# A graph layer's edge sort: three f32 record fields replaced by seven bf16 pieces

## The edit

The two node numbers are each split in a high part (a multiple of 64) and a low part (below 64), and the weight in three bf16 pieces whose sum is the f32 weight. The seven pieces are made once, for all edges, ahead of the first group. The one-hots (`in_slot`, `in_tile`, `in_bin`) and the record are bf16; the numbers that are compared with are held as full bf16 tensors, so that both inputs of a comparison have step one in their innermost dimension. One operation on 128x1792 elements makes all seven fields of a chunk, where three operations on 128x256 made three. The matmul of `reorder` is bf16 with 224 columns, read from the record with a step of eight elements, instead of f32 with 96 contiguous ones. `read_list` adds the pieces up in f32.

```diff
-    FIELDS = 3
+    FIELDS = 7
+    LOW = 64
...
+        piece = sb("piece", [P, FIELDS, COLS], BF16)
+        bin_b = sb("bin_b", [P, COLS], BF16)
+        bin_no = sb("bin_no", [P, BINS, GE], BF16)
+        tile_of = sb("tile_of", [P, GT, CH], BF16)
+        in_bin = sb("in_bin", [P, BINS, GE], BF16)
...
+        in_tile = sb("in_tile", [P, GT, CH], BF16)
+        record = [sb(f"record{k}", [P, FIELDS, GT, CH], BF16) for k in range(2)]
+        in_slot = [sb(f"in_slot{k}", [P, CH, P], BF16) for k in range(2)]
+        place_b = sb("place_b", [P, GE], BF16)
...
-                    last = pe.matmul(in_order, in_slot[k % 2][:, c, :], record[k % 2][:, c, :, :].rearrange("p f t -> p (f t)"),
+                    last = pe.matmul(in_order, in_slot[k % 2][:, c, :], record[k % 2][:, :, :, c],
...
-                dve.tensor_tensor(in_bin[:, :, :], edges_of(bin_f, g).unsqueeze(1).to_broadcast([P, BINS, GE]),
-                                  iota[:, 0:BINS].unsqueeze(2).to_broadcast([P, BINS, GE]), ALU.is_equal)
+                dve.tensor_tensor(in_bin[:, :, :], edges_of(bin_b, g).unsqueeze(1).to_broadcast([P, BINS, GE]),
+                                  bin_no[:, :, :], ALU.is_equal)
...
+                dve.tensor_copy(place_b[:, :], place_i[:, 1, :])
...
-                dve.tensor_tensor(in_tile[:, :, :], place_i[:, 1, own].unsqueeze(2).to_broadcast([P, CH, GT]),
-                                  iota[:, 0:GT].unsqueeze(1).to_broadcast([P, CH, GT]), ALU.is_equal)
-
-            def make_field(g, k, f):
-                if f == 0:
-                    dve.drain()
-                    if g * CHUNKS + k >= 2:
-                        dve.wait_ge(reordered, g * CHUNKS + k - 1)
-                last = dve.tensor_tensor(record[k % 2][:, :, f, :], in_tile[:, :, :],
-                                         edges_of(edge[:, f, :], g, k).unsqueeze(2).to_broadcast([P, CH, GT]), ALU.mult)
-                if f == FIELDS - 1:
-                    last.then_inc(record_ready, 1)
+                dve.tensor_tensor(in_tile[:, :, :], place_b[:, own].unsqueeze(1).to_broadcast([P, GT, CH]),
+                                  tile_of[:, :, :], ALU.is_equal)
+
+            def make_record(g, k):
+                dve.drain()
+                if g * CHUNKS + k >= 2:
+                    dve.wait_ge(reordered, g * CHUNKS + k - 1)
+                first = g * GE + k * CH
+                dve.tensor_tensor(record[k % 2][:, :, :, :], in_tile[:, :, :].unsqueeze(1).to_broadcast([P, FIELDS, GT, CH]),
+                                  piece[:, :, first:first + CH].unsqueeze(2).to_broadcast([P, FIELDS, GT, CH]), ALU.mult)\
+                    .then_inc(record_ready, 1)
...
-                dve.tensor_copy(gather_i[h][:, :], in_order[:, GT:2 * GT])
-                dve.tensor_copy(listed[h][:, :, :], in_order.rearrange("p (f t) -> p f t", f=FIELDS)[:, 0:3:2, :])
+                part = in_order.rearrange("p (f t) -> p f t", f=FIELDS)
+                dve.tensor_copy(parts[:, :, :], part[:, 1:FIELDS:2, :])
+                dve.drain()
+                dve.tensor_tensor(node[h], part[:, 0, :], parts[:, 0, :], ALU.add)
+                dve.tensor_tensor(gather_i[h][:, :], part[:, 2, :], parts[:, 1, :], ALU.add)
+                dve.tensor_tensor(weight[h], part[:, 4, :], parts[:, 2, :], ALU.add)
...
+                dve.tensor_tensor(weight[h], in_order[:, 6 * GT:7 * GT], weight[h], ALU.add)
...
-            dve.tensor_copy(edge[:, 0, :], edge_i[:, 0, :])
-            dve.tensor_copy(edge[:, 1, :], edge_i[:, 1, :])
-            dve.drain()
+            dve.tensor_copy(piece[:, 4, :], weight_in[:, :])
+            for end in range(2):
+                dve.tensor_scalar(edge_part[:, 0, :], edge_i[:, 1 - end, :], LOW * (LOW - 1), None, ALU.bitwise_and)
+                dve.tensor_scalar(edge_part[:, 1, :], edge_i[:, 1 - end, :], LOW - 1, None, ALU.bitwise_and)
+                dve.drain()
+                dve.tensor_copy(piece[:, 2 - 2 * end, :], edge_part[:, 0, :])
+                dve.tensor_copy(piece[:, 3 - 2 * end, :], edge_part[:, 1, :])
+                dve.drain()
             dve.tensor_scalar(edge_i[:, 0, :], edge_i[:, 0, :], 7, None, ALU.arith_shift_right)
-            dve.drain()
-            dve.tensor_copy(bin_f, edge_i[:, 0, :])
+            for k in range(2):
+                dve.tensor_tensor(weight_in[:, :], weight_in[:, :], piece[:, 4 + k, :], ALU.subtract)
+                dve.drain()
+                dve.tensor_copy(piece[:, 5 + k, :], weight_in[:, :])
+                dve.drain()
+            dve.tensor_copy(bin_b[:, :], edge_i[:, 0, :])
...
-                for k, at_steps in enumerate(((23, 24, 27), (29, 30, 32), (36, 39, 43), (46, 48, 49))):
-                    if step in at_steps:
-                        make_field(g, k, at_steps.index(step))
+                if step in (24, 30, 39, 48):
+                    make_record(g, (24, 30, 39, 48).index(step))
```

More of the change, by code:

```diff
@@ L60, in gps_layer @@
     assert NG == (NT + 1) // 2 and NT == U * TURNS and GE * NG == COLS and 0 < LAST_ROW <= COLS and ETILES % WS == 0
+    assert N <= LOW * LOW
     assert NT % YS == 1 and NT // YS == 6 and 2 * KC * HID == 2 * YS * C and GE % CH == 0 and GT % GC == 0 and CROSS % 2 == 0 and CROSS <= 32 and GT % BATCH == 0 and CROSS % BATCH == 0
@@ L120, in gps_layer @@
         edge_i = sb("edge_i", [P, 2, COLS], I32)
-        edge = sb("edge", [P, FIELDS, COLS])
-        bin_f = edge_i[:, 1, :].bitcast(F32)
-        in_bin = sb("in_bin", [P, BINS, GE])
+        weight_in = sb("weight_in", [P, COLS])
+        edge_part = sb("edge_part", [P, 2, COLS], I32)
+        piece = sb("piece", [P, FIELDS, COLS], BF16)
[3 more added lines that the diff above has]
+        in_bin = sb("in_bin", [P, BINS, GE], BF16)
         count = sb("count", [P, 1 + BINS * GE])
-        in_tile = sb("in_tile", [P, CH, GT])
-        record = [sb(f"record{k}", [P, CH, FIELDS, GT]) for k in range(2)]
-        in_slot = [sb(f"in_slot{k}", [P, CH, P]) for k in range(2)]
+        in_tile = sb("in_tile", [P, GT, CH], BF16)
+        record = [sb(f"record{k}", [P, FIELDS, GT, CH], BF16) for k in range(2)]
+        in_slot = [sb(f"in_slot{k}", [P, CH, P], BF16) for k in range(2)]
+        place_b = sb("place_b", [P, GE], BF16)
         place_i = sb("place_i", [P, 3, GE], I32)
@@ L139, in gps_layer @@
         cross_row = [sb(f"cross_row{h}", [1, CROSS], I32) for h in range(2)]
+        parts = sb("parts", [P, 3, GT])
         gather_i = [sb(f"gather_i{h}", [P, GT], I32) for h in range(2)]
@@ L205, in gps_layer @@
             bank[7][:, 0:BINS], bank[7][0:BINS, 32:33], bank[7][0:GT, 40:40 + BINS], bank[7][:, 72:72 + GT],
-            bank[7][:, 128:128 + FIELDS * GT])
-        turned_list, picked_list = bank[7][0:GT, 256:256 + P], bank[7][:, 384:384 + CROSS]
+            bank[7][:, 104:104 + FIELDS * GT])
+        turned_list, picked_list = bank[7][0:GT, 352:352 + P], bank[7][:, 480:480 + CROSS]
         edges_padded, edges_loaded, weights_loaded, first_weights, zero_pad = sem("edges_padded"), sem("edges_loaded"), sem("weights_loaded"), sem("first_weights"), sem("zero_pad")
@@ L280, in _ @@
             sp.wait_ge(edges_padded, 1)
-            for a, b in ((edge_i[:, 0, :], src), (edge_i[:, 1, :], dst), (edge[:, 2, :], edge_weight)):
+            for a, b in ((edge_i[:, 0, :], src), (edge_i[:, 1, :], dst), (weight_in[:, :], edge_weight)):
                 sp.dma_start(a[0:P - 1, :], b[0:(P - 1) * COLS].rearrange("(p c) -> p c", c=COLS)).then_inc(edges_loaded, 16)
@@ L568, in _ @@
             pool.memset(edge_i[96:P, :, LAST_ROW:COLS], 0)
-            pool.memset(edge[96:P, 2, LAST_ROW:COLS], 0.0)
+            pool.memset(weight_in[96:P, LAST_ROW:COLS], 0.0)
             pool.drain().then_inc(edges_padded, 1)
@@ L595, in _ @@
             pool.iota(bin_base[:, :], [[P, CROSS]], base=P, channel_multiplier=0, allow_small_or_imprecise_dtypes=True)
+            pool.iota(bin_no[:, :, :], [[1, BINS], [0, GE]], base=0, channel_multiplier=0, allow_small_or_imprecise_dtypes=True)
+            pool.iota(tile_of[:, :, :], [[1, GT], [0, CH]], base=0, channel_multiplier=0, allow_small_or_imprecise_dtypes=True)
             pool.iota(tile_start[:, :], [[P, GT]], base=0, channel_multiplier=0, allow_small_or_imprecise_dtypes=True)
@@ L1078, in mark_tiles @@
                 dve.drain()
-                dve.tensor_tensor(in_tile[:, :, :], place_i[:, 1, own].unsqueeze(2).to_broadcast([P, CH, GT]),
-                                  iota[:, 0:GT].unsqueeze(1).to_broadcast([P, CH, GT]), ALU.is_equal)
-            def make_field(g, k, f):
-                if f == 0:
-                    dve.drain()
-                    if g * CHUNKS + k >= 2:
-                        dve.wait_ge(reordered, g * CHUNKS + k - 1)
-                last = dve.tensor_tensor(record[k % 2][:, :, f, :], in_tile[:, :, :],
-                                         edges_of(edge[:, f, :], g, k).unsqueeze(2).to_broadcast([P, CH, GT]), ALU.mult)
```

(7 more changed lines are left out.)

## The computation

```python
xn = _layernorm(x, axis=-1)
msgs = edge_val[:, None] * x[edge_col]                       # here x is xn
agg = jax.ops.segment_sum(msgs, edge_row, num_segments=N)    # 53125 edges
gnn = jnp.einsum('nf,of->no', agg, W) + b
# linear attention over all nodes: elu(q)+1, elu(k)+1, KV, Wm, layernorm, W1, relu, W2, layernorm
x = x + gnn + mix(xn)
# top 2 of 16 experts per node: silu(x@w1) * (x@w2) @ w3, weighted by the gates
x = x + ffn(_layernorm(x))
```

## Baseline

| what | us |
|---|---|
| median of 3 runs | 1375.06 (1374.99 to 1375.97) |
| the profiled execution's own time | 1373.69 |
| its span | 1371.9 |
| TensorE busy in the span | 1151.0 (84%) |
| VectorE busy | 859.8 (63%) |
| GpSimd busy | 609.7 (44%) |
| ScalarE busy | 534.9 (39%) |
| from 400 to 460 us (group loop): TensorE, VectorE busy of 60 | 55.09, 51.06 |
| from 50 to 100 us (head, sort of group 0): TensorE, VectorE busy of 50 | 23.47, 33.40 |
| mean granted TensorE clock | 0.927 of full speed |

### Its profile

The page is one execution under the profiler, slowest core; times in us unless marked ns, Lnnn a source line. Parts: engine busy times, 40 slices in busy tenths (PEclk is TensorE's granted clock), DMA queues, the critical chain, the costliest instruction groups (busy, mean ns, idle before and its releaser), DMA issues.

```text
span 1371.9 us, 21680 instructions
## 1 busy us (share of the span) xinstructions
PE 1151.0 (84%) x6831; PEld 1017.2 (74%) x6831; DVE 859.8 (63%) x1960; ACT 534.9 (39%) x1247; POOL 609.7 (44%) x584
## 2 busy tenths in 40 slices
PE   4268979899998999989989899780699999999980
PEld 3158968687786877867868787580599999999980
DVE  5643468988888888888888887858222222222225
ACT  2154657466484573755747654031011111111100
POOL 1705345656556575475665656002233333333320
PEclk9579989999999999999999999955799999999995
DMA  3212122222222222222222222022499999999948
GB/s 117 84 62 85 56 77 70 72 69 85 69 77 77 69 86 71 69 85 70 81 73 67 85 74 85 1 94 104 163 332 324 337 331 330 338 328 334 335 170 280
DMA packets 118282, 196.12 MB, mean 143 GB/s; under 512 B 13436, under 2 KB 67514, under 8 KB 118202
## 3 DMA queue, kind: packets, MB, share of 16 engines
q1 hardware_dynamic: 92090, 123.82, 27.0%
q0 software_dynamic: 26112, 71.34, 16.7%
HBM read 177.12 MB, written 17.99 MB: 142 GB/s over the span
## 4 chain that ended last, share of the span: by engine, by line
PE 51%; DVE 22%; DVEq 10%; issue 8%; SPq 4%; ACT 4%; DMA 2%; ACTq 0%; POOL 0%; POOLq 0%
PE psum L971 17%; PE psum L981 8%; PE psum L895 5%; DVE agg L1198 5%; DVE agg L1204 4%; PE psum L905 3%; PE psum L686 3%; PE psum L782 2%; ACT in_slot L387 2%; PE psum L712 2%; SPq L283 2%; PE psum L730 2%; PE psum L834 2%; DVE hot L1191 1%; DVEq L1283 1%
## 5 line engine op out<-in xcount | busy, mean ns | idle before, releaser
L624 POOL DMA_INDIRECT arena<-y_rows,gather_i x416 | 440.2, 1058 | 339.1 <-PE psum L895 143.4
L895 PE MATMUL psum<-arena,hot 128*128 128x256 f32 x832 | 221.2, 395 | 12.5 <-issue 4.6
L1198 DVE TENSOR_TENSOR agg<-psum,agg 128x256 f32 x416 | 174.5, 419 | 46.5 <-PE psum L895 21.5
L473 ACT ACTIVATE arena<-arena,listed 128x256 f32<-128x256 f32 x416 | 175.0, 495 | 65.3 <-DMA arena<-y_rows,gather_i 65.3
L895 PEld LDWEIGHTS psum<-arena,hot 128*128 128x128 f32 x832 | 150.8, 194 | 49.2 <-issue 20.1
L971 PEld LDWEIGHTS psum<-arena 128*128 128x128 f32 x1536 | 181.4, 194 | 4.9 <-issue 2.5
L971 PE MATMUL psum<-arena 128*128 128x128 f32 x1536 | 181.9, 278 | 2.0 <-DVE arena L1517 2.0
L1524 DVE TENSOR_TENSOR arena<-psum,arena 128x512 f32<-128x512 f32 x64 | 44.3, 692 | 204.9 <-PE psum L971 204.9
L563 ACT ACTIVATE arena<-psum 128x512 f32<-128x512 f32 x64 | 38.2, 597 | 335.1 <-PE psum L971 335.1
L646 POOL DMA_INDIRECT chosen_rows<-arena,back_at x64 | 63.2, 987 | 220.1 <-DVE arena L1531 215.4
L905 PE MATMUL psum<-arena,hot 128*128 x624 | 150.8, 382 | 1.5 <-DVE agg L1204 0.6
(11 more groups left out here) (208 smaller groups left out, 1636.8 us busy)
## 6 DMA issues: line engine op xcount, KB each, us to landing
arena<-in_L_ffn_w_dram SPq DMA_DIRECT2D x144, 512.0 KB, 5.9
xnT<-in_L_ffn_w_dram SPq DMA_DIRECT2D x48, 512.0 KB
arena<-y_rows,gather_i POOLq DMA_INDIRECT x416, 2.8
arena<-chosen_rows SPq DMA_DIRECT2D x8, 640.0 KB, 9.0
y_rows<-w SPq DMA_DIRECT2D x6, 512.0 KB, 2.9
agg<-in_x_dram SPq DMA_DIRECT2D x4, 640.0 KB, 6.7
n_rows<-arena SPq DMA_DIRECT2D x4, 640.0 KB
out_dram<-agg SPq DMA_DIRECT2D x4, 640.0 KB
```

Of the source, the lines that this page charges most:

```text
L473: last = act.activation(rows[h][:, t, :], rows[h][:, t, :], ACT.Copy, scale=weight[h][:, t:t + 1])
L624: pool.indirect_dma_start(rows[h][:, t, :], None, y_rows, bass.IndirectOffsetOnAxis(ap=gather_i[h][:, t:t + 1], axis=0)).then_inc(gathered ...
L895: pe.matmul(bank_of(g, t // 2)[:, (t % 2) * C:(t % 2 + 1) * C], hot[:, n % HOTS, :], rows[h][:, t, :], start=True, stop=True).then_inc(met, 1)
L1198: dve.tensor_tensor(own, bank_of(g, t // 2)[:, (t % 2) * C:(t % 2 + 1) * C], own, ALU.add).then_inc(evicted, 1)
```

## Measured

The edit cost 6.8% of the run time.

The kernel became slower: 1470.67 us (median of 9 runs, 1460.46 to 1475.3) against 1376.06 us (10 runs, 1374.99 to 1378.37), a ratio of 1.068 with a 95% interval of 1.0654 to 1.0707. The forecast was 1353 us. The profiled execution took 1464.83 us and has a span of 1463.1 us.

The account below looks back on a forecast made before the run. TensorE and VectorE were taken to hold each other up in the group loop, VectorE carrying more. About 2 us less per group, 22 us over 11 groups, with the head even, gave 1375 - 22 = 1353 us, range 1332 to 1375.

Parts of the forecast that it names:

- TensorE's term of the sum: Sort's product in the group loop: bf16 chunk 0.98 us instead of 1.96, about 1 us less for the chunk on the chain.
- one chunk of four on the chain of waits: Group loop: TensorE saves about 4 us per group, but only one chunk of it lies on the chain.
- VectorE with the larger part of it: Group loop: the chain changes between TensorE and VectorE several times per 54 us group, VectorE carrying the larger part.
- an all-bf16 operation on 1792 elements would take 1.06 us: VectorE's record: 1.06 us for three times 0.43, from an uncontended cast's 0.5 ns per element beyond 0.16 us.
- The rival that was put against the forecast: VectorE's bf16 product stays at 1.03 ns per element: record 2.0 us, 3.5 us more per group, about 1398 us; slower 0.15.
- the 0.8 us per group of the forecast: VectorE in the loop: about 1.9 us less per group for record and marks, 1.1 given back by the list.
- The head: Before the loop: +4 us for eleven more operations before the scan, about -4 us from eight chunks of groups 0 and 1.

## Review

### Why the prediction was wrong

**The cause of the loss is the step of the product's reads.** The changed `reorder` reads its 224 bf16 columns from the record with a step of eight elements, 16 bytes. A chunk, the eight products that put 1024 edges in order, took 3.33 us from start to end. With contiguous reads and the same work on all engines it took 0.93 us, and the kernel 1379.8 us instead of 1470.7 (its list is then not the sorted one, but no work is left out). So 91 of the 95 us of loss are this step. With steps of four and two elements a chunk took 1.76 and 0.96 us, and in the f32 kernel of before a step of 32 bytes took it from 1.92 to 2.96 us.

**The step of the prediction that failed** is TensorE's term of the sum. It took a bf16 chunk, with one instruction in place of two, to cost 0.98 us "at the same pace" as the f32 chunk of 1.96 us, and so to save 1 us. The instructions of before read their columns contiguously, and their pace of 0.12 us was carried over to a read with a step, although the diff shows the step. For contiguous reads the pace is right (0.93 us a chunk); for the reads of this kernel a chunk costs 3.2 us along the chain of waits, 1.2 us more than before instead of 1 us less, in each of 52 chunks. The Trainium skill, "SBUF — State Buffer", in a note of the section "Door 1: The DMA port swizzle", says that SBUF is read in lines of 16 bytes, with full speed as long as a line is hit at least twice, and gives eight bf16 elements as how far one can stride for free. The runs differ: eight elements, one hit per line, are the slowest bf16 case (3.33 us), at four elements, two hits per line, a chunk still took 1.76 us instead of 0.93, and only four hits per line (0.96 us) were nearly free.

**What is on the chain had been read from the kernel before and did not stay so.** The forecast had one chunk of four on the chain of waits, and VectorE with the larger part of it. For the kernel before this is so: followed in stretches of 10 us through the loop, its chain is 31% TensorE's and 50% VectorE's and its sequencer's. And with half of the f32 products left out, which makes a chunk 1 us shorter, the loop took 1.1 us less per group, where the forecast had put 1 us on such a saving (the kernel 16.6 us less, a third of the 51 us that TensorE saved). In the changed kernel the chain is 66% TensorE's and 20% VectorE's, and the loop grew by as much as TensorE's busy time (76.9 and 77.5 us). It is a matter of how long the chunk is: from contiguous reads to a step of four elements (0.93 to 1.76 us a chunk, 43 us in all, with 0.16 us more per record for VectorE) the kernel lost 13.1 us, at most a third; from there to a step of eight (1.76 to 3.33 us, 82 us in all, with the 0.16 us given back) it lost 77.7 us, nearly all of it. The weight read from the chain held for chunks up to about the length of those of before, and not beyond.

**The granted clock was left out.** Its mean over the loop fell from 0.98 to 0.95. Two products that the diff does not touch are busy 17.9 us longer in the loop, of TensorE's 77.5, and eight of the attention's products took 0.90 us where the granted clock was 1.00 and 1.76 us where it was 0.50. Here are four stretches of the changed kernel (us, busy and count of TensorE, its weight loads, VectorE, ScalarE, GpSimd; the last three figures are granted clock, DMA share and GB/s), and the two chunks that lie in the first and second:

```profile
495.20:498.40 3.20, 3.20 (x10) 1.06 (x9) 2.66 (x9) 0.30 (x1) 1.89 (x2) 0.96 0.34 95
...
500.10:503.20 3.10, 3.10 (x10) 1.15 (x8) 1.58 (x2) 3.03 (x8) 1.00 (x1) 0.50 0.13 42
...
490.00:500.00 10.00, 10.00 (x38) 6.58 (x37) 8.22 (x16) 6.75 (x19) 5.47 (x5) 0.91 0.26 79
500.00:510.00 10.00, 10.00 (x32) 6.82 (x31) 6.29 (x13) 5.24 (x13) 3.68 (x4) 0.58 0.13 38
```

```profile
495.12 3.33 PE L696 MATMUL psum<-record,in_slot 128*128 128x224 bf16 x8
499.95 3.35 PE L696 MATMUL psum<-record,in_slot 128*128 128x224 bf16 x8
```

Between the two the clock went from 2.4 to 1.2 GHz, though TensorE is shown as busy in all 20 us from 490 to 510; and the chunk took 3.33 and 3.35 us. So the time of a product with this step followed its reads and not the clock. That these slow products themselves brought the clock down is not shown: in the run with a step of two elements, whose products are fast, the clock in the loop was down to 0.94 too.

**VectorE was forecast right in its rates and wrong in its worth.** That an all-bf16 operation on 1792 elements would take 1.06 us was an extrapolation; it took 1.09. This agrees with the Trainium skill, "VectorE: DVE Perf Modes", whose perf-mode tier table has `tensor_tensor` in bf16 at half its f32 time. The rival that was put against the forecast, that it would go at full length, 2.0 us, did not happen. (Its 3.5 us more per group is not what the rows add up to: four records of 0.7 us more and 1.1 us for the list are 3.9 us.) Added up instruction by instruction, VectorE's work in the loop fell from 662.1 to 653.5 us, the 0.8 us per group of the forecast (its busy time, which counts overlapping instructions once, by 1 us).

But the gain was not there, and it would not have been with contiguous reads either. That kernel took 1379.8 us, and the f32 kernel with half of its products left out, whose chunks are about as short (0.93 and 1.03 us), took 1359.5 us. So what the change does on VectorE, with all that follows from it, costs about 20 us. By stage (us of the profiled executions):

| kernel | loop starts | loop | TensorE busy in the loop | granted clock |
|---|---|---|---|---|
| before | 176.4 | 708.1 | 643.8 | 0.98 |
| changed | 190.8 | 785.0 | 721.3 | 0.95 |
| changed, contiguous reads | 174.7 | 715.9 | 613.6 | 0.97 |
| before, half of the products | 173.6 | 695.6 | 606.8 | 0.99 |

One part of the 20 us is measured by itself: reading the list from seven pieces, 8.9 us (with it read as before, 1370.9 us). The pieces' making in the head is 1.1 us of it. The 10 us left are not isolated. Two candidates show in the traces. The first is the clock: between the last two rows of the table, three f32 products that the diff does not touch are busy 12.8 us longer. The second is the record made in one operation of 1.09 us at one step of the loop, with evictions and one-hots behind it: TensorE waited 20.8 us for the one-hots of `add_up` instead of 12.1, and 5.5 us for the record instead of 0.5.

**The head** was forecast even (+4 for the preparation, -4 for eight shorter chunks). The scan did start 4.2 us later, but between the two kernels with short chunks the loops begin only 1.1 us apart, and eight shorter chunks by themselves are worth 2.8 us (176.4 to 173.6). In the changed kernel the chunks were longer, and the loop began 14.4 us later. With contiguous reads it began 1.7 us earlier than before.

### What to carry to other kernels

When a layout is changed so that the engine that writes runs faster, look at what the step does to the engine that reads: here VectorE saved about 0.2 us per record and TensorE paid 1.2 us in the product that reads it. Take the cost of an instruction from a row with the same access pattern, or else put the step among the rivals. And what time on an engine is worth is not one number: the loop was balanced closely enough that TensorE's time counted at most a third up to a chunk of 1.8 to 2 us, and nearly in full beyond. A saving read from the chain also says nothing of what the other side of the change costs: here VectorE's instructions became some 9 us shorter in the loop, and the kernel with contiguous reads was still 3.4 us slower than before.

### What the runs showed of the hardware

- A bf16 product whose 224 columns are read from SBUF with a step costs 1.86 ns per column at 16 bytes (3.33 us by 1792 columns), 0.98 ns at 8 bytes, and hardly more than contiguous at 4 bytes (0.54 against 0.52 ns). In f32 it costs 1.93 ns per column and instruction at 32 bytes against 1.25 contiguous (2.96 and 1.92 us by 1536).
- The time of the product with a step of 16 bytes did not depend on the granted clock (3.33 and 3.35 us at 0.96 and 0.50), where eight contiguous f32 products of 132 columns took 0.90 us at 1.00 and 1.76 us at 0.50. The clock fell while TensorE was shown as busy.
- VectorE's all-bf16 operation takes 1092 ns for 1792 elements when its innermost runs have eight elements and 625 ns for 896 with four, but 551 ns for 448 with two; and f32 writes with a step of 32 bytes took 620 ns for 256 elements, contiguous ones 420.
